# Two reductions across partitions moved from POOL to PE and DVE, and weight preparation moved into the last pairs of the attention layers

**Profile.** The page is one execution under the profiler, slowest core; times in us unless marked ns, Lnnn a source line. Parts: engine busy times, 40 slices in busy tenths (PEclk is TensorE's granted clock), DMA queues, the critical chain, the costliest instruction groups (busy, mean ns, idle before and its releaser), DMA issues. The chain is left out here.

```text
span 826.0 us, 24224 instructions
## 1 busy us (share of the span) xinstructions
PE 724.6 (88%) x9204; PEld 589.7 (71%) x9204; DVE 566.8 (69%) x1595; ACT 415.1 (50%) x879; POOL 429.1 (52%) x496
## 2 busy tenths in 40 slices
PE   3699999999999999999999946999999999566565
PEld 2487888788888888788888734888888888434343
DVE  4576687678767876786676334767666776369996
ACT  2244544454545444544445403556656565238887
POOL 3574566557655755585557014555555555145540
PEclk9699999999999999999999965999999999868988
DMA  9300000000000000000000000000000000000001
GB/s 261 82 2 10 10 2 10 8 8 0 8 8 8 0 8 8 8 0 8 0 0 2 2 8 8 6 11 5 8 5 6 8 4 1 1 1 13 26 25 39
DMA packets 23388, 12.91 MB, mean 16 GB/s; under 512 B 6272, under 2 KB 22480, under 8 KB 23344
## 3 DMA queue, kind: packets, MB, share of 16 engines
q1 hardware_dynamic: 22528, 11.96, 5.4%
q10 hardware_dynamic: 816, 0.36, 0.2%
HBM read 10.21 MB, written 2.10 MB: 15 GB/s over the span
## 5 line engine op out<-in xcount | busy, mean ns | idle before, releaser
L517 POOL TENSOR_TENSOR a_turned<-a_turned,a_rope 128x512 f32<-128x512 f32 x64 | 81.9, 1279 | 166.6 <-DVE a_turned L601 166.6
L745 ACT ACTIVATE a_probs<-bank 77x512 f32<-77x512 f32 x128 | 71.0, 592 | 64.7 <-PE bank L895 63.8
L598 DVE TENSOR_TENSOR a_straight<-bank,a_rope 128x512 f32<-128x512 f32 x64 | 44.1, 689 | 61.7 <-PE bank L825 57.6
L726 ACT COPY a_vs<-bank 77x512 f32<-77x512 f32 x64 | 37.3, 583 | 95.9 <-PE bank L825 95.9
L518 POOL TENSOR_TENSOR a_qr<-a_straight,a_turned 128x512 f32<-128x512 f32 x64 | 82.3, 1286 | 5.0
L626 DVE TENSOR_REDUCE a_am<-bank 128x6 bf16<-128x462 f32 (+1 forms) x96 | 50.3, 581 | 37.7 <-PE bank L869 37.7
L891 PE MATMUL bank<-a_qr,a_kr 64*77 64x128 f32 x1024 | 70.5, 277 | 2.3 <-ACT a_probs L745 0.6
L891 PEld LDWEIGHTS bank<-a_qr,a_kr 64*77 64x77 f32 x1024 | 55.8, 143 | 16.9 <-ACT a_fold L740 8.9
L907 PE MATMUL bank<-a_vs,a_probs 77*64 77x65 f32 x2048 | 67.1, 223 | 0.0
L927 PE MATMUL bank<-a_wo,a_oTn 128*128 128x128 f32 x512 | 65.8, 283 | 0.0
L907 PEld LDWEIGHTS bank<-a_vs,a_probs 77*64 77x64 f32 x2048 | 62.6, 138 | 3.9
(11 more groups left out here) (233 smaller groups left out, 1929.8 us busy)
## 6 DMA issues: line engine op xcount, KB each, us to landing
a_ctx_in<-in_ctx SPq DMA_DIRECT2D x32, 77.0 KB
out<-x_all SPq DMA_DIRECT2D x8, 256.0 KB, 2.3
x_all<-in_x_dram SPq DMA_DIRECT2D x7, 256.0 KB, 6.1
a_mask_in<-in_mask SPq DMA_DIRECT2D x16, 77.0 KB
a_wq<-in_Wq SPq DMA_DIRECT2D x1, 512.0 KB, 4.5
a_wk<-in_Wk SPq DMA_DIRECT2D x1, 512.0 KB, 6.2
a_wv<-in_Wv SPq DMA_DIRECT2D x1, 512.0 KB, 7.1
a_wo<-in_Wo SPq DMA_DIRECT2D x1, 512.0 KB, 8.3
```

The lines of the kernel that those rows point to most:

```text
L517: steps.link(nc.gpsimd.tensor_tensor(tv, tv, rope[:, 1:2, :].broadcast_to([128, 4, S]), ALU.mult))
L745: nc.scalar.activation(probs[:, 4 * g:4 * g + 4, :], ps[ST_BANK[g]][0:KL, :].rearrange("p (h s) -> p h s", s=S), ACT.Exp).then_inc(s_free[ ...
```

**Starting point.**

- time, median of 3 executions: 827.38 us (826.33 to 830.23)
- the profiled execution's own time, its span: 827.78 us, 826.0 us
- busy PE, DVE, ACT, POOL: 88%, 69%, 50%, 52% of the span
- PE busy from 470 to 475 us, from 480 to 485 us, from 485 to 490 us: 5.00, 0.00, 2.90 us
- PE busy from 705 to 710 us, from 710 to 715 us, from 715 to 720 us: 4.88, 0.00, 1.88 us
- granted TensorE clock, mean of the run: 0.943 of full speed

**Computes.**

```python
# layer 0 FFN (kernel 128x128, a 128x16, b 16x128)
scale = jnp.max(jnp.abs(w)) / 7.0
w = jnp.clip(jnp.round(kernel / scale), -8.0, 7.0) * scale
y = x @ w + bias + (x @ a) @ b
# layer 1 FFN (three matrices of 512x128 or 128x512)
def _weight_quant(w):
    scale = 1.0 / jnp.clip(jnp.mean(jnp.abs(w)), 1e-05)
    return jnp.clip(jnp.round(w * scale), -1.0, 1.0) / scale
def _act_quant(x):
    scale = 127.0 / jnp.clip(jnp.max(jnp.abs(x), axis=-1, keepdims=True), 1e-05)
    return jnp.clip(jnp.round(x * scale), -128.0, 127.0) / scale
# the whole
x = x + xattn0(layernorm(x), ctx, mask0)
x = x + ffn0(layernorm(x))
x = x + xattn1(layernorm(x), ctx, mask1)
x = x + ffn1(layernorm(x))
```

**Patch.** Both partition_all_reduce operations go. In their place PE transposes the column of row values, broadcast over 128 columns, so that each partition holds all 128 values in PSUM, and DVE reduces that row. The layer 0 weight preparation is done within the last pair of the first block, ahead of the last slot's end, and uses both banks pa. In the second block the sums' transposes and weight transposes use bank pm in place of pa. The statistics, normalisation and rounding of the first group of rows for the last FFN move one to two slots earlier, and quantising of the second and third matrix moves from the end of a slot to ahead of its normalisation.

```diff
@@ -126,36 +126,42 @@
...
         self.w_max, self.step, self.inverse = sb("w_max", [D, 1], F32), sb("step", [D, 2], F32), sb("inverse", [D, 1], F32)
         self.lora_aT = sb("lora_aT", [16, D], F32)
-        self.row_max, self.step_max, self.lora_turned, self.lora_sbuf, self.lora_done, self.ready = (
+        self.row_max, self.max_turned, self.max_read, self.lora_turned, self.lora_sbuf, self.lora_done, self.ready = (
             ctx.enter_context(nc.semaphore("f0_" + n))
-            for n in ("row_max", "step_max", "lora_turned", "lora_sbuf", "lora_done", "w_ready"))
-
-    def pool(self, pool):
-        pool.wait_ge(self.row_max, 1)
-        self.nc.gpsimd.partition_all_reduce(self.step[:, 0:1], self.w_max[:], 128, R_MAX).then_inc(self.step_max, 1)
-
-    def dve(self, dve, steps, bank):
+            for n in ("row_max", "max_turned", "max_read", "lora_turned", "lora_sbuf", "lora_done", "w_ready"))
+
+    def row_maxima(self, dve):
+        dve.wait_ge(self.t["later_in"], self.t["later_all"])
+        self.nc.vector.tensor_reduce(self.w_max[:], self.t["f0"]["w"][:], AX, ALU.max,
+                                     apply_absolute_value=True).then_inc(self.row_max, 1)
+
+    def quantise(self, dve, steps, lora_bank, max_bank):
         vector, w, step = self.nc.vector, self.t["f0"]["w"], self.step
-        dve.wait_ge(self.t["later_in"], self.t["later_all"])
-
-        vector.tensor_reduce(self.w_max[:], w[:], AX, ALU.max, apply_absolute_value=True).then_inc(self.row_max, 1)
-        dve.wait_ge(self.step_max, 1)
+        dve.wait_ge(self.max_turned, 1)
+        steps.link(vector.tensor_reduce(step[:, 0:1], max_bank[:, 0:D], AX, ALU.max))
         steps.link(vector.tensor_scalar(step[:, 1:2], step[:, 0:1], 1.0 / 7.0, None, ALU.mult))
         steps.link(vector.reciprocal(self.inverse[:], step[:, 1:2]))
...
         steps.link(vector.tensor_scalar(w[:], w[:], -8.0, step[:, 1:2], ALU.max, ALU.mult))
         dve.wait_ge(self.lora_turned, 1)
-        vector.tensor_copy(self.lora_aT[:], bank[0:16, 0:D]).then_inc(self.lora_sbuf, 1)
+        vector.tensor_copy(self.lora_aT[:], lora_bank[0:16, 0:D]).then_inc(self.lora_sbuf, 1)
+
+    def add_lora(self, dve, lora_bank):
+        w = self.t["f0"]["w"]
         dve.wait_ge(self.lora_done, 1)
-        vector.tensor_tensor(w[:], bank[:, D:2 * D], w[:], ALU.add).then_inc(self.ready, 1)
-
-    def pe(self, pe, bank):
-        tensor, f0 = self.nc.tensor, self.t["f0"]
-        pe.wait_ge(self.t["later_in"], self.t["later_all"])
-        tensor.transpose(bank[0:16, 0:D], f0["lora_a"][:], self.t["ident"][:]).then_inc(self.lora_turned, 1)
+        self.nc.vector.tensor_tensor(w[:], lora_bank[:, D:2 * D], w[:], ALU.add).then_inc(self.ready, 1)
+
+    def turn(self, pe, lora_bank, max_bank):
+        tensor, ident = self.nc.tensor, self.t["ident"]
+        pe.wait_ge(self.row_max, 1)
+        tensor.transpose(max_bank[:, 0:D], self.w_max[:].broadcast_to([D, D]), ident[:]).then_inc(self.max_turned, 1)
+        tensor.transpose(lora_bank[0:16, 0:D], self.t["f0"]["lora_a"][:], ident[:]).then_inc(self.lora_turned, 1)
+
+    def lora(self, pe, lora_bank):
         pe.wait_ge(self.lora_sbuf, 1)
-        tensor.matmul(bank[:, D:2 * D], self.lora_aT[:], f0["lora_b"][:], start=True, stop=True).then_inc(self.lora_done, 1)
+        self.nc.tensor.matmul(lora_bank[:, D:2 * D], self.lora_aT[:], self.t["f0"]["lora_b"][:], start=True,
+                              stop=True).then_inc(self.lora_done, 1)
...
@@ -266,16 +272,21 @@
         last.then_inc(self.w_sums, 1)
-    def weight_mean(self, pool):
+    def magic(self, pool):
         self.nc.gpsimd.memset(self.plus_magic[:], MAGIC).then_inc(self.magic_set, 1)
         self.nc.gpsimd.memset(self.minus_magic[:], -MAGIC).then_inc(self.magic_set, 1)
-        pool.wait_ge(self.magic_set, 2)
-        pool.wait_ge(self.w_sums, 1)
-        self.nc.gpsimd.partition_all_reduce(self.w_mean[:], self.w_abs[:], 128, R_ADD).then_inc(self.w_means, 1)
-
-    def weight_steps(self, dve, steps):
+
+    def turn_sums(self, pe, bank):
+        pe.wait_ge(self.w_sums, 1)
+        for n in range(3):
+            last = self.nc.tensor.transpose(bank[:, D * n:D * n + D], self.w_abs[:, n:n + 1].broadcast_to([D, D]),
+                                            self.t["ident"][:])
+        last.then_inc(self.w_means, 1)
+
+    def weight_steps(self, dve, steps, bank):
         vector = self.nc.vector
         dve.wait_ge(self.w_means, 1)
+        steps.link(vector.tensor_reduce(self.w_mean[:], bank[:, 0:3 * D].rearrange("p (n d) -> p n d", d=D), AX, ALU.add))
         steps.link(vector.tensor_scalar(self.w_mean[:], self.w_mean[:], 1.0 / (FF * D), 1e-5, ALU.mult, ALU.max))
...
@@ -455,6 +466,10 @@
         return not isinstance(p, int) or p + 2 < PAIRS
+    def last_pair(p):
+
+        return isinstance(p, int) and p == PAIRS - 1
+
     def a_count(p, task):
...
@@ -548,7 +563,6 @@
         pairs_loop(pool, slot, steps, 14)
         t["start"].deviation(pool, 0)
-        t["ffn_weights"].pool(pool)
         t["start"].bias(pool, 0, t["f0"]["bias"], (t["later_in"], t["later_all"]))
...
@@ -673,12 +687,16 @@
             first = isinstance(b, int) and b == 0
             if j == 0:
+                if last_pair(p):
+                    t["ffn_weights"].row_maxima(dve)
                 if more:
                     rope_queries(p + 1, 1 - P, 0)
...
                 if not first:
                     residual(b - 1)
+                if last_pair(p):
+                    t["ffn_weights"].quantise(dve, steps, pa[0], pa[1])
                 if more:
                     rope_queries(p + 1, 1 - P, 2)
...
@@ -696,20 +714,21 @@
                     rope_keys(p + 1, 1 - P, 2)
                 residual(b - 1)
+                if last_pair(p):
+                    t["ffn_weights"].add_lora(dve, pa[0])
                 normalise(b)
                 if more:
...
                 if more_pre(p):
                     split_turned(p + 2, P)
-            if isinstance(p, int) and p == PAIRS - 1:
+            if last_pair(p):
                 if j == 0:
+                    t["start"].statistics(steps, 0)
                     t["start"].masks(dve, steps)
                 else:
-                    t["start"].statistics(steps, 0)
+                    t["start"].rows(dve, steps, 0)
         pairs_loop(dve, slot, steps, 40)
-        t["ffn_weights"].dve(dve, steps, pa[0])
-        t["start"].rows(dve, steps, 0)
         residual(B - 1)
...
@@ -958,6 +977,11 @@
                 if not first:
                     out_projection(b - 1)
+                if last_pair(p):
+
+                    pe.wait_ge(a_free[0], 6 * PAIRS)
+                    pe.wait_ge(a_free[1], 6 * PAIRS)
+                    t["ffn_weights"].turn(pe, pa[0], pa[1])
                 turn_maxima(b + 1, P, 1)
                 for r in range(3):
...
@@ -975,6 +999,8 @@
                     project_keys(p + 1, 2)
                 out_projection(b - 1)
+                if last_pair(p):
+                    t["ffn_weights"].lora(pe, pa[0])
                 for r in range(3):
                     values(b, P, j, r)
...
@@ -990,8 +1016,6 @@
         pairs_loop(pe, slot)
-        pe.wait_ge(a_free[0], 6 * PAIRS)
-        t["ffn_weights"].pe(pe, pa[0])
         out_projection(B - 1)
...
@@ -1181,13 +1205,13 @@
                 out_bias(p + 2)
             if j == 1 and last_pairs(p, 2):
-                front.weight_mean(pool)
-            if j == 0 and last_pairs(p, 1):
+                front.magic(pool)
                 front.inverse_deviation(pool, steps, 0)
                 front.normalised_rows(pool, steps, 0)
+            if j == 0 and last_pairs(p, 1):
+                front.round_rows(pool, steps, 0)
         pairs_loop(pool, slot, steps, 4)
-        front.round_rows(pool, steps, 0)
     @block.vector
...
@@ -1280,6 +1304,8 @@
             if j == 1 and more_pre(p):
                 normalised_rows(p + 2)
+            if last_pairs(p, 1):
+                front.quantise_weight(steps, 1 + j)
             if not first:
...
@@ -1291,20 +1317,18 @@
                 if j == 0:
                     front.weight_sums(dve, steps)
-                else:
-                    front.weight_steps(dve, steps)
-                    front.quantise_weight(steps, 0)
-            if last_pairs(p, 1):
-                if j == 0:
                     front.gather(steps, 0)
                     front.aggregate(steps)
                     front.variances(steps)
-                front.quantise_weight(steps, 1 + j)
+                else:
+                    front.weight_steps(dve, steps, pm)
+                    front.quantise_weight(steps, 0)
+            if last_pairs(p, 1) and j == 0:
+                front.row_maxima(dve, steps, 0)
+                front.row_steps(steps, 0)
         pairs_loop(dve, slot, steps, 40)
         normalise(B - 1)
-        front.row_maxima(dve, steps, 0)
-        front.row_steps(steps, 0)
         residual(B - 1)
...
```

(12 more changed lines are left out.)

**Effect.** Faster: a run takes 2.6% less time than it did.

The changed kernel takes 806.47 us (median, 804.76 to 807.47) beside 827.81 us of the kernel before: the ratio is 0.9737, with a 95% interval of 0.9713 to 0.9761. The profiled execution's own time is 804.76 us, its span 803.0 us (826.0 before), and the mean granted TensorE clock 0.96 of full speed (0.943 before). The changed kernel's profiled execution is its fastest, so the spans differ by a little more (23.0 us) than the medians (21.3 us).

What follows compares the result with a forecast made beforehand. Both attention blocks were taken as bound by PE until their last slots, where the order of work lets POOL stop everything. Sum: 11.5 - 1.5 + 8 + 2 = 20 us, so 807.4 us; range 801 to 813 us.

Steps and rivals of the forecast that it cites:

- The first block's end: End of the first block: only the last projection left behind the last slot, block ending near 482 instead of 493.5, 11.5 us less.
- The give-back: Last pair of the first block: preparation now standing ahead of DVE's normalisations, put at 1.5 us lost again.
- The second block's end: Second block: DVE's 7.95 us wait for the sums goes, for about 0.5 us of row reduction; 8 us net.
- the rounding that leaves the block's end: Second block: the rounding that ended it at 734.11 plus 1.04 us no longer stands at its end.
- moved statistics: Second block: statistics put earlier delay one earlier normalisation, about 1.5 us.
- The clock: Starts of the second block and last FFN: shorter pause may hold the clock up for part, some 2 us off.
- The feared stall in every slot of the last pairs: Last pairs: work ahead of normalisations stalls PE, clock stays low, eating 20 us and 5 more: 832 us; slower given 0.01.

**Why the prediction was right, and where its terms were off.**

The main cause of the measured gain is that the two operations of POOL over all partitions are off the path. Each took about 0.4 us of work, but POOL began it 5.6 and 5.9 us after its operation before, and after the first of them POOL's next ordinary operation, the bias that closed the first block, started only 7.20 us after it. Meanwhile DVE, and with it PE, stood. With these operations alone exchanged for PE transposes and DVE row reductions, and nothing moved, the kernel took 810.9 us beside 829.0 us (ratio 0.9793), where the full change has a ratio of 0.9737; by the spans that is 16.8 of 23.0 us. The other 6.2 us came from preparing the first weights within the last pair: 3.8 us in the first block and 2.4 us in the stretch behind it (with this move and the exchange, but the second block's work left where it was, the span is 803.0 us as well). With POOL's operation issued twice in a row the second started 0.3 us after the first and the kernel took 829.7 us beside 829.0 us: the cost is the change-over, not the reduction.

Point by point:

- **The first block's end.** The prediction took 11.5 us off (block end from 493.5 to near 482 us) and gave 1.5 us back for DVE's work put ahead of normalisations. The second block's first matmul moved from 493.71 to 482.51 us, 11.20 us and not 10. Both terms were off. The give-back was 0.63 us: from the last pair's first output projection to its final transposes it is 12.93 us before (464.36 to 477.29 us) and 13.56 us after (464.92 to 478.48 us). All of it is PE's own new work, two transposes (0.22 us) and the low-rank product (0.41 us). DVE's quantising cost nothing, since it (467.21 to 469.10 us) fell into the time in which PE was busy with the value products (2.09 us from 467.17 us), and PE had scores and folds of 1.10 and 0.64 us to do before it needed the delayed normalisation. From those transposes on, the way to the second block shrank from 16.42 to 4.03 us, 12.39 us and not 11.5. The last 0.56 us of the difference stood already ahead of the last pair, before anything that was changed.
- **How the first block's gain comes about.** With the exchange alone the second block started at 486.30 us, 7.4 us earlier; moving the preparation into the last pair gave another 3.8 us, 1.7 of them because the last projection then runs at full clock (2.05 us, not 3.78 us). With POOL's operations kept and all work moved, the second block started at 483.09 us, 10.6 us earlier. So here the move alone brings nearly all of the 11.2 us, and the exchange alone two thirds.
- **The second block's end.** The prediction counted 8 us net; the stretch from the weights' row sums to the last FFN went from 34.16 to 24.62 us, 9.54 us. Its reason was partly wrong. It counted the rounding that leaves the block's end as a gain against 1.5 us for moved statistics. With the exchange alone the same stretch was 24.42 us, and with the full change less the second block's moves it was 24.41 us and the kernel took 805.11 us (ratio 0.9745, against 0.9737). So the moves there brought nothing, and the exchange all of it. With POOL's operations kept and the work moved, the stretch was even longer than before, 39.04 us, and the kernel took 820.44 us beside 829.0 us. The gain of the exchange is more than the 7.95 us for which DVE stood, less 0.55 us for the reduction: behind the stall PE worked at half clock at first (granted clock 0.50 from 715 to 720 us) and again towards the block's end, where the same value matmuls took 1.89 us and not 1.11 us.
- **Where the moves' gain in the second block went.** The counted gain is there: with the exchange alone POOL's rounding ended 2.0 us after DVE's last row of the block, and in the changed kernel it is over long before. But, placed earlier, POOL's row operations on 128x512 elements ran beside DVE's quantising. Four quantising steps took 1.03, 1.14, 1.08 and 1.14 us, where with the exchange alone they took 0.48, 0.43, 0.52 and 0.43 us: 2.5 us more of DVE. With POOL's operations cut to 8 of 128 columns these steps were 0.55, 0.43, 0.48 and 0.43 us and the stretch 22.50 us. So without the collision the moves would have brought about 2 us. In the Trainium skill, SBUF — State Buffer, section "Who interferes with whom", the read and write port pair that DVE shares with POOL is an exclusive lock, which a tensor_scalar in a two-port mode also wants. By that rule a blocked step ends shortly after POOL's operation; the trace agrees: each of the four ends 0.28 us after a POOL operation (POOL to 700.82 us and DVE to 701.10 us, 702.00 and 702.28, 707.25 and 707.53, 708.42 and 708.70).
- **The clock.** The prediction gave 2 us for a clock that stays up for part of the second block's start and of the last FFN's start. The stretch behind the first block is 1.08 us shorter and that of the last FFN 1.18 us shorter. The first is seen in the granted clock: full (2.4 GHz) for the first 4 us of the second block, where it was at half (1.2 GHz) before. Other traces bear it out: the three executions whose second block began at half clock took 207.78, 208.93 and 209.08 us from there to the weights' row sums, and the five whose granted clock was 0.76 to 1.00 in its first 4 us took 206.69 to 207.12 us. With the exchange alone it began at half clock: PE had stood from 479.2 to 481.1 us and worked thinly. The second half of this step failed: at the start of the last FFN the granted clock was 0.50 for some 12 us in both kernels. What made that stretch 1.18 us shorter stays open; with the exchange alone it was already 0.95 us shorter. So the 2 us came out near the mark in part by luck.
- **The sum.** Forecast 20 us, measured 21.3 us between the medians and 23.0 us between the spans. By the spans the first block gave 1.2 us more than counted, the second 1.5 us and the two clock stretches 0.3 us. The feared stall in every slot of the last pairs did not come: in the first block DVE's work there fell into its idle time, and in the second the longer quantising and the rounding that left the block's end about cancelled.

One rule of choice is worth a remark. In the Trainium skill, GPSIMD Engine Reference, section "Engine selection", a reduction along the partitions is given to GPSIMD (POOL). Here the measurement decides otherwise for 128 values: 0.71 us from the row maxima to the maximum on all partitions by PE and DVE, 6.6 us by POOL, where POOL had an ordinary operation just before.

**What to carry to other kernels.**

Where a seldom used kind of POOL operation stands between two engines' work, look at the idle time ahead of it and at POOL's next operation behind it, not at its own 0.4 us: a transpose of the broadcast column on PE and a row reduction on DVE did the same for one column in 0.71 us. If POOL must do it, start it where POOL is idle for longer than both change-overs together: with POOL idle from 455 to 472 us around it, the second block started within 0.6 us of the kernel without it. When POOL's row work is moved earlier, check what DVE does at that time: the same tensor_scalar took 0.43 us alone and 1.14 us beside it.

**What the hardware showed that was not expected.**

- The change-over of POOL is a cost at both sides: the reduction starts 5.53 to 5.89 us after POOL's operation before it, at all seven places in four kernels, and where an ordinary operation was wanted at once it started 7.20 and 7.42 us after the reduction (6.67 us after two in a row).
- The change-over ahead does not wait for the input. With the operation moved forward, POOL's operation before it ended at 455.24 us, the row maxima stood at 458.76 us, and the reduction began at 460.77 us: 5.53 us after the one and 2.01 us after the other.
- At each turn POOL's queue has a pair of MODIFY_POOL_CONFIG instructions (479.4 and 485.4 us in the kernel before), and between two reductions in a row it has none.
- A pause of PE ahead of a block costs behind it too: with the exchange alone PE stood for 2 us, and the stretch after the first block was 2.4 us longer than in the changed kernel (209.08 to 206.70 us), at half clock where the changed kernel had full clock for 4 us.
- DVE's quantising steps on SBUF operands were held up by POOL's row operations to more than double (0.43 to 1.14 us).
